# Padding rows filled by eight transfers, the first maxima turned inside the prologue, and three buffer fills moved to VectorE

## The chip, the cores and the metric

The kernel runs on one core of a Trainium2 chip. The metric is the device time of one execution in microseconds. Before the change the median of three runs is 1410.8 us (1410.33 to 1411.72). The trace that is read below comes from one more execution, taken by the hardware profiler.

## The reference, cut to what matters

Two layers of a language model over 2 x 1024 tokens of width 256. Only layer 0's start is touched by the change.

```python
h = take(quantised_table, x)                       # gather one row of 256 per token
h = h + attention0(layernorm(h))                   # 16 heads of width 16
h = h + experts0(layernorm(h))                     # 8 routed experts, top 2, and a shared one
h = h + chebyshev_attention1(layernorm(h))
h = h + experts1(layernorm(h))                     # 8 experts, top 2

def attention0(x):                                 # per batch and head
    s = q @ k.T / sqrt(16)
    m = max(s, axis=-1)                            # one maximum per query
    e = exp(s - m)
    return ((e @ v) / (sum(e) + 1e-8)) @ Wo.T + bo
```

## The kernel before

The program is a row of blocks: `stage_attention` (embedding, projections, attention of layer 0), `stage_router` and `stage_experts` of layer 0, `stage_chebyshev`, and a router and experts for layer 1. Inside a block each engine has its own list of instructions, in the order written, and semaphores tie them together. SP issues nearly all transfers, on one queue.

**The front** (`embed_qkv`). POOL fills three buffers (L258, L260: the columns of the staged values that hold ones and zeros; L262: `MP`, the buffer in which maxima are gathered before they are turned). Then it waits for the token ids and issues 16 indirect gathers of embedding rows (L265), four to a group. VectorE turns each group into `h` and normalises it; TensorE transposes and projects; the projections are split into three bf16 parts, written to DRAM (L241) and read back in another layout, 12 transfers of 128 KB per iteration (`load_operands`, L204).

**The attention** runs over eight iterations (`it`) of four heads. An iteration has two halves (`qb`) of 512 queries, a half 16 units (`u`). Scores are computed twice. First as "score blocks" (`score_block`, L595: 128 queries by 1024 keys, two matmuls), only to find each query's maximum: VectorE reduces a block (`row_max`, L549), and 16 blocks give the maxima of one half. POOL splits these 16 columns into three bf16 parts in `MP` (`max_parts`, L471 to L477), TensorE turns them (`turn_max`, L601), ScalarE keeps them (`keep_rows`, L511), and SP brings them into three extra rows of the query operand by way of DRAM (`max_rows`: L439 to DRAM, a wait for its landing, L441 back). Then `scores_t` (L626) computes the scores again, transposed, with the maximum already subtracted by those extra rows; ScalarE takes the exponential (L529) and `times_v` (L635) multiplies by the values. `scores_t` of a half's first unit waits for that half's rows of maxima.

The score blocks run `LEAD` = 26 ahead of the units. So a prologue computes blocks 0 to 25 before the first unit: each waits for the reduction of three blocks earlier, since three pairs of PSUM banks are used in turn. Behind the prologue stand the first turn (half 0), `scores_t` of unit 0, and the iterations. Inside an iteration the turn for the next half stands at unit 8, and the next half's first `scores_t` seven units behind it.

**SP's list in the attention.** After the front: the rows of maxima of half 0; the 4.6 MB load of `w1` for the experts (L446); the operands of iteration 2 (12 transfers, L204); then the **padding rows**: `rows0`, the buffer in DRAM into which tokens are sorted by expert, is filled whole with a padding row (39 tiles of 128 rows of 1088 bytes, 5304 KB, one transfer, L455), and a tile of `rows1` with the same row (L457); then the rows of maxima of halves 1 and 2. Each later iteration issues operands and then two rows of maxima. The router's POOL list waits for the padding (`pads_in`) before it does anything.

Of the kernel before, what the change touches and what calls it, by code (L numbers as in the profile page):

```python
# [27 lines left out]
P = 128  # L28
B, S, D = 2, 1024, 256
T = B * S  # L30
NT = T // P
KD = D // P
H, DH = 16, 16
HG = 4
NG = H // HG
NIT = B * NG
# [5 lines left out]
NRT = (TOP_K * T) // P + NE - 1  # L42
# [16 lines left out]
ROW = C_TO + NE  # L59
TRASH = P  # L60
# [18 lines left out]
K_PAD = K_J + P  # L79
# [28 lines left out]
def step_counter(engine, sem, start=0):  # L108

    count = [start]  # L110

    def link(ins):
        ins.then_inc(sem, 1)
        count[0] += 1
        engine.wait_ge(sem, count[0])

    return link
# [89 lines left out]
def embed_qkv(nc, mem, io, sem):  # L207
# [11 lines left out]
    filled, ones_in = sem("a_filled"), sem("a_ones_in")  # L219
# [35 lines left out]
        sp.wait_ge(part3, NP)  # L255

    def on_gpsimd(pool):
        nc.gpsimd.memset(mem.vst[:, :, :, :, DH:DH + 1], 1.0).then_inc(filled, 1)  # L258
        pool.wait_ge(filled, 1)
        nc.gpsimd.memset(mem.vst[:, :, :, :, DH + 1:32], 0.0).then_inc(filled, 1)  # L260
        pool.wait_ge(filled, 2)
        nc.gpsimd.memset(mem.MP[:, :, :], 0.0).then_inc(filled, 1)  # L262
        pool.wait_ge(ids_in, 16)
        for i in range(NT):
            nc.gpsimd.indirect_dma_start(  # L265
                out=emb[:, i, :], out_offset=None, in_=io["tok"],
                in_offset=bass.IndirectOffsetOnAxis(ap=mem.ids[:, i:i + 1].bitcast(U32), axis=0),
                bounds_check=VOCAB - 1, oob_is_err=False).then_inc(mem.back[i // 4], 16)

    def on_vector(dve):  # L270
        link = step_counter(dve, step)
        dve.wait_ge(const_in, 16)
        nc.vector.tensor_copy(mem.ident_bf[:, :], mem.ident)
        nc.vector.memset(mem.ones_bf[:, :], 1.0)
        nc.vector.memset(mem.zero_bf[:, :], 0.0)
        nc.vector.memset(mem.ones[:, :], 1.0)
        nc.vector.tensor_copy(mem.tri_bf[:, :], mem.const[:, K_TRI:K_TRI + P])

        def embed(c):

            g = slice(4 * c, 4 * c + 4)
            dve.wait_ge(mem.back[c], 64)
            nc.vector.tensor_scalar(sc2[:, g, :], emb[:, g, D:D + 2], 1e-8, 2.0, ALU.max, ALU.mult).then_inc(h_ready, 1)

            nc.vector.tensor_scalar(emb[:, g, 0:D], emb[:, g, 0:D], 0.0, 0.5, ALU.is_ge, ALU.subtract).then_inc(h_ready, 1)
            dve.wait_ge(h_ready, 3 * c + 2)

            nc.vector.tensor_tensor(
                mem.h[:, g, :].rearrange("p i (g c) -> p i g c", g=2),
                emb[:, g, 0:D].rearrange("p i (g c) -> p i g c", g=2),  # L290
                sc2[:, g, :, None].broadcast_to([P, 4, 2, P]), ALU.mult).then_inc(h_ready, 1)
            dve.wait_ge(h_ready, 3 * c + 3)

        def third_part(n):
            dve.wait_ge(part2, n + 1)
            nc.vector.tensor_tensor(parts[:, n % 4, 2, :], rest[:, n % 2, :], parts[:, n % 4, 1, :],
                                    ALU.subtract).then_inc(part3, 1)

        def split(n):
            dve.wait_ge(part1, n + 1)  # L300
            if n >= 2:
                dve.wait_ge(part3, n - 1)
            nc.vector.scalar_tensor_tensor(rest[:, n % 2, :], mem.ps[:, n % 4, :], 0.25 if (n // 2) % 2 == 0 else 1.0,
                                           parts[:, n % 4, 0, :], ALU.mult, ALU.subtract).then_inc(rest_ok, 1)
            if n >= 1:
                third_part(n - 1)

        def follow(c):

            for n in SPLITS[c]:  # L310
                split(n)

        norm_rows(nc, dve, link, mem, 0, embed, follow, xn_ready, ahead=0)
        third_part(NP - 1)
# [71 lines left out]
def stage_attention(nc, mem, io, sem):  # L386
# [10 lines left out]
    MH = HG * 4  # L397
    LEAD = MH + 10
    TURN_OUT, NORMALISE, TURN_MAX = 4, 5, 8
    QO, KO = mem.QO, mem.KO  # L400
    assert MH == UH
    front = embed_qkv(nc, mem, io, sem)
# [24 lines left out]
    def first_pair(n):  # L427

        return slice(2 * (n % 3), 2 * (n % 3) + 2)

    with nc.Block() as block:
        @block.sync
        def _(sp):
            def max_rows(G):
                it, qb = G // 2, G % 2
                sp.wait_ge(mt_kept, G + 1)
                if G >= 2:
                    sp.wait_ge(row_in[qb], 16 * (G // 2))
                sp.dma_start(mem.row_dram[qb], mem.mTs[0:48, qb, :]).then_inc(row_out, 16)  # L439
                sp.wait_ge(row_out, 16 * (G + 1))  # L440
                sp.dma_start(QO[KROWS:KMAX, it % 3, :, qb * N:(qb + 1) * N],  # L441
                             mem.row_dram[qb].rearrange("(a h q) p -> a h (q p)", a=3, h=HG)).then_inc(row_in[qb], 16)

            front["sync"](sp)
            max_rows(0)
            sp.dma_start(mem.w1, io["w1"].rearrange("e p n -> p e n")).then_inc(mem.experts_in, 16)  # L446
            for it in range(NIT):
                if it + 2 < NIT:
                    if it >= 1:
                        sp.wait_ge(pv_done, 2 * UH * it)  # L450
                    load_operands(sp, mem, it + 2)
                if it == 0:

                    pad = mem.const[:, None, K_PAD:K_PAD + ROW]
                    sp.dma_start(mem.rows[0].rearrange("(j p) c -> p j c", p=P),  # L455
                                 pad.broadcast_to([P, NRT, ROW])).then_inc(mem.pads_in, 16)
                    sp.dma_start(mem.rows[1][T:T + TRASH, :], mem.const[:, K_PAD:K_PAD + ROW]).then_inc(mem.pads_in, 16)  # L457
                for G in (2 * it + 1, 2 * it + 2):
                    if G < 2 * NIT:
                        max_rows(G)  # L460

        @block.gpsimd
        def _(pool):
# [123 lines left out]
        def _(pe):  # L587
# [11 lines left out]
            def turn_max(G, qb, bank):  # L599
                pe.wait_ge(mp_step, 4 * G + 4)  # L600
                nc.tensor.transpose(mem.ps[:, bank, 0:64].bitcast(BF16), mem.MP[:, qb, :],  # L601
                                    mem.ident_bf[:, :]).then_inc(mt_ready, 1)
# [81 lines left out]
            for n in range(LEAD):  # L684
                if n >= 3:
                    pe.wait_ge(ms_free, n - 2)
                score_block(n // MH, 0, n % MH, first_pair(n))
            turn_max(0, 0, 6)
            scores_t(0, 0, 0, 0)
            body(0, 0)  # L690
            with nc.tensor.Fori(0, 2) as r:
# [28 lines left out]
def stage_router(nc, mem, io, sem, layer):  # L720
# [41 lines left out]
    with nc.Block() as block:  # L762
# [40 lines left out]

        @block.gpsimd
        def _(pool):
            pool.wait_ge(mem.pads_in, 32)
            if layer == 0:

                pool.wait_ge(xn_ready, NT)
                pool.wait_ge(mem.experts_in, 16 * 5)  # L810
                nc.gpsimd.tensor_tensor(mem.h[:, :, :], mem.h[:, :, :],
                                        mem.b2[:, NE:NE + 1, :].broadcast_to([P, NT, D]), ALU.add).then_inc(s_bias, 1)
                pool.wait_ge(slots_ready, 1)
                for k in range(TOP_K):
                    for i in range(NT):
                        nc.gpsimd.indirect_dma_start(
                            out=rows, out_offset=bass.IndirectOffsetOnAxis(ap=mem.slots[:, k, i:i + 1].bitcast(U32), axis=0),
                            in_=mem.xw[:, i, :], in_offset=None,
                            bounds_check=NRT * P - 1, oob_is_err=False).then_inc(sent, 16)
                pool.wait_ge(sent, 16 * TOP_K * NT)  # L820
            else:


                pool.wait_ge(tile_known, 1)
                nc.gpsimd.tensor_tensor(marks[:, :, 0, :], at_tile,
                                        mem.const[:, K_TOK:K_TOK + 1, None].broadcast_to([P, NS, NRT]),
                                        ALU.mult).then_inc(marked, 1)
                for k in range(TOP_K):
                    nc.gpsimd.tensor_tensor(marks[:, k * NT:(k + 1) * NT, 1, :], at_tile[:, k * NT:(k + 1) * NT, :],
                                            mem.const[:, K_J + 1:K_J + 1 + NT, None].broadcast_to([P, NT, NRT]),  # L830
                                            ALU.mult).then_inc(marked, 1)

                pool.wait_ge(rows_out, 16)
                pool.wait_ge(ids_ready, 1)
                for j in range(4):
                    gather_rows(nc, mem, mem.row_ids[:, j:j + 1], j)
# [1155 lines left out]
```

## Time and profile before

| | |
|---|---|
| median of three runs | 1410.8 us |
| the profiled execution's own time | 1413.03 us |
| its span (first to last instruction) | 1411.2 us |
| TensorE busy | 1219.3 us (86%) |
| VectorE, ScalarE, POOL busy | 705.8, 491.0, 252.0 us |
| mean granted TensorE clock | 0.925 of full speed |

The profiled execution's time is 1.8 us more than its span and 2.2 us more than the median of the runs. Times in the rows count from the start of the span. A row of the timeline merges neighbouring instructions of one line: "x4" is four of them, and what stands in brackets is the engine's idle time ahead of the first, with what ended it.

### The profile page before, as it was taken

The page shows a single profiled execution, that of the slowest core. Times are in us where ns is not written, and L with a number is a line of the kernel's source. Part 1 is how long each engine was busy: PE and PEld are TensorE (multiplying, and loading weights), DVE is VectorE, ACT ScalarE, POOL GpSimd, SP SyncE. Part 2 cuts the span into 40 slices and gives each one's busy share as a digit, 9 for nine tenths or more (in the row PEclk, how much of TensorE's full clock was granted, in tenths as well). Part 3 has the DMA queues.
Part 4 walks back from the last instruction along what each step waited for, and adds up shares of the span by engine and source line. Part 5 has one row for each costly group of instructions (what it writes and reads, how often), then busy time and mean ns, then how long its engine had stood idle before and what let it go on. Part 6 is the DMA issues. An engine that isn't in the chain of part 4 may idle for free. (4 is left out here: it accounts for less than half of the span.)

```text
span 1411.2 us, 22052 instructions
## 1 busy us (share of the span) xinstructions
PE 1219.3 (86%) x7532; PEld 741.3 (53%) x7533; DVE 705.8 (50%) x1307; ACT 491.0 (35%) x958; POOL 252.0 (18%) x257
## 2 busy tenths in 40 slices
PE   4976899999999997879981969824999999999996
PEld 2511233322333253545540423514999999999995
DVE  6685688886888337236656668671111111111111
ACT  2514577766777742123321542311111111111110
POOL 5020000000000002722335000021222222222221
PEclk9958899999999998989995989956999999999999
DMA  4639033302300040222216000525667666766661
GB/s 119 181 100 307 15 41 47 47 6 44 47 2 3 1 162 1 111 73 81 86 50 226 0 1 1 194 84 207 224 210 234 225 205 212 235 221 205 217 233 24
DMA packets 57950, 165.15 MB, mean 117 GB/s; under 512 B 8433, under 2 KB 38321, under 8 KB 51603
## 3 DMA queue, kind: packets, MB, share of 16 engines
q1 hardware_dynamic: 46214, 142.89, 31.6%
q0 software_dynamic: 11664, 21.32, 6.8%
q8 instruction: 43, 0.70, 0.2%
q14 instruction: 29, 0.24, 0.1%
HBM read 133.90 MB, written 31.20 MB: 117 GB/s over the span
## 5 line engine op out<-in xcount | busy, mean ns | idle before, releaser
L549 DVE TENSOR_REDUCE NM<-banks 128x1 f32<-128x1024 f32 x256 | 300.6, 1218 | 86.7 <-PE banks L595 85.3
L529 ACT ACTIVATE arena<-banks 128x512 f32<-128x512 f32 x512 | 266.6, 603 | 119.7 <-PE banks L626 117.4
L1430 PE MATMUL banks<-arena 128*128 128x128 f32 x2496 | 287.5, 276 | 1.2 <-DVE arena L1371 1.2
L1430 PEld LDWEIGHTS banks<-arena 128*128 128x128 f32 x2496 | 284.3, 193 | 1.4 <-ACT arena L1323 1.4
L1456 PE MATMUL banks<-arena 128*128 x780 | 182.4, 381 | 2.5 <-DVE arena L1391 1.1
L1371 DVE TENSOR_TENSOR arena<-arena,banks 128x1024 f32<-128x1024 f32 x39 | 47.6, 1221 | 265.3 <-PE banks L1430 265.3
L626 PE MATMUL banks<-arena 99*128 99x512 bf16 x512 | 155.2, 389 | 25.9 <-DMA arena<-max_rows 22.9
L595 PE MATMUL banks<-arena 96*128 96x512 bf16 x512 | 171.6, 409 | 6.1 <-DMA arena<-qk_parts 3.4
L1456 PEld LDWEIGHTS banks<-arena 128*128 128x128 f32 x780 | 142.2, 190 | 21.4 <-issue 5.3
L635 PE MATMUL banks<-arena 128*32 128x512 f32 x1024 | 146.5, 612 | 0.0
L1323 ACT ACTIVATE arena<-banks 128x256 f32<-128x256 f32 x78 | 29.4, 377 | 290.7 <-PE banks L1411 290.1
L626 PEld LDWEIGHTS banks<-arena 99*128 99x128 bf16 x512 | 40.4, 98 | 154.5 <-DVE NM L549 74.6
L595 PEld LDWEIGHTS banks<-arena 96*128 96x128 bf16 x512 | 48.7, 99 | 113.1 <-ACT arena L529 44.5
L1316 ACT ACTIVATE arena<-banks 128x512 f32<-128x512 f32 x78 | 42.3, 594 | 130.6 <-PE banks L1430 130.6
L1114 POOL DMA_INDIRECT arena<-rows,next_ids x35 | 34.4, 984 | 295.0 <-DVE next_ids L1350 295.0
L174 PE MATMUL banks<-const,xw 128*128 128x128 f32 x128 | 24.4, 346 | 64.7 <-DVE xw L150 64.7
L1421 PE MATMUL banks<-arena 128*128 x156 | 75.3, 605 | 0.0
L1391 DVE TENSOR_SCALAR arena<-banks,arena 128x256 f32<-128x256 f32 x39 | 18.9, 484 | 104.0 <-PE banks L1456 104.0
L1272 POOL DMA_INDIRECT out_rows<-arena x39 | 61.8, 1585 | 48.8 <-DVE arena L1391 38.4
L1411 PE MATMUL banks<-const,arena 128*128 128x128 f32 x156 | 31.3, 284 | 31.0 <-PEq L762 29.8
L1255 POOL DMA_INDIRECT parts<-arena x39 | 37.8, 970 | 98.7 <-DVE arena L1391 98.7
L174 PEld LDWEIGHTS banks<-const,xw 128*128 128x128 f32 x128 | 18.6, 174 | 69.8 <-DVE xw L150 49.3
(187 smaller groups left out, 1135.3 us busy)
## 6 DMA issues: line engine op xcount, KB each, us to landing
arena<-in_gu SPq DMA_DIRECT2D x39, 2048.0 KB, 7.6
arena<-qk_parts SPq DMA_DIRECT2D x96, 128.0 KB, 5.9
arena<-in_dn SPq DMA_DIRECT2D x8, 1024.0 KB, 11.7
qk_parts<-arena SPq DMA_DIRECT2D x16, 384.0 KB, 3.1
rows<-const SPq DMA_DIRECT2D x1, 5304.0 KB, 30.7
arena<-rows SPq DMA_DIRECT2D x39, 136.0 KB, 2.1
arena<-in_w SPq DMA_DIRECT2D x1, 4608.0 KB, 16.2
arena<-parts SPq DMA_DIRECT2D x8, 512.0 KB, 7.8
```

What stands on the lines that cost most here:

```text
L174: ins = nc.tensor.transpose(mem.ps[:, bank(c) + k, (i % 4) * P:(i % 4 + 1) * P], source(i, k), mem.ident)
L529: nc.scalar.activation(mem.e[:, u % 4, j * N:(j + 1) * N], mem.ps[:, pair_of(unit_mod(s, qb, u)).start + j, :], ACT.Exp).then_inc(exp_done, 1)
L549: nc.vector.tensor_reduce(mem.NM[:, qb, mb:mb + 1], mem.ps[:, pair, :], AX.XY, ALU.max, negate=True).then_inc(ms_free, 1)
L595: ins = nc.tensor.matmul(mem.ps[:, pair.start + kh, :], QO[0:KROWS, s, hh, q0:q0 + P], KO[0:KROWS, s, hh, kh * N:(kh + 1) * N], start=True ...
L626: nc.tensor.matmul(mem.ps[:, bank + j, :], KO[0:KMAX, s, hh, kc * P:(kc + 1) * P], QO[0:KMAX, s, hh, qb * N:(qb + 1) * N], start=True, sto ...
L635: ins = nc.tensor.matmul(mem.ps[32 * hh:32 * hh + 32, 6 + qb, :], mem.vst[:, s, kc, hh, :], mem.e[:, u % 4, j * N:(j + 1) * N], start=(kc ...
L1272: nc.gpsimd.indirect_dma_start(out=acc, out_offset=bass.IndirectOffsetOnAxis(ap=meta[:, (s - LAG) % 4, NE:NE + 1].bitcast(U32), axis=0), i ...
L1316: ins = nc.scalar.activation(g[:, p, q * N:(q + 1) * N], mem.ps[:, GU[0] + q, :], ACT.Gelu)
L1371: nc.vector.tensor_tensor(hT[:, p, :, :].rearrange("p c t -> p (c t)"), g[:, p, :], mem.ps[:, GU[1]:GU[1] + 2, :].rearrange("p a b -> p (a ...
L1421: ins = nc.tensor.matmul(mem.ps[:, GU[p], :], xgT[:, p, k, :], w[:, k, :], start=(k == 0), stop=(k == KD - 1))
L1430: ins = nc.tensor.matmul(at, mem.gu[:, p, k, f * P:(f + 1) * P], xgT[:, p, k, :], start=(k == 0), stop=(k == KD - 1))
L1456: ins = nc.tensor.matmul(mem.ps[:, Y, 0:D], hT[:, p, c, :], w2[:, c, :], start=(c == 0), stop=(c == FT - 1))
```

## The change

Three edits. SP no longer fills the padding in one piece behind the operands of iteration 2; a new function `fill_rows(it)` fills 4 or 5 of the 39 tiles behind the two rows of maxima of each iteration, and the tile of `rows1` goes with the first. The first turn moves from behind the prologue to behind its block 20 (`FIRST_TURN` = 16 + 4). The three buffer fills move from POOL to the head of VectorE's list.

```diff
     def on_gpsimd(pool):
-        nc.gpsimd.memset(mem.vst[:, :, :, :, DH:DH + 1], 1.0).then_inc(filled, 1)
-        pool.wait_ge(filled, 1)
-        nc.gpsimd.memset(mem.vst[:, :, :, :, DH + 1:32], 0.0).then_inc(filled, 1)
-        pool.wait_ge(filled, 2)
-        nc.gpsimd.memset(mem.MP[:, :, :], 0.0).then_inc(filled, 1)
         pool.wait_ge(ids_in, 16)
...
     def on_vector(dve):
         link = step_counter(dve, step)
+        nc.vector.memset(mem.vst[:, :, :, :, DH:DH + 1], 1.0).then_inc(filled, 1)
+        nc.vector.memset(mem.vst[:, :, :, :, DH + 1:32], 0.0).then_inc(filled, 1)
+        nc.vector.memset(mem.MP[:, :, :], 0.0).then_inc(filled, 1)
         dve.wait_ge(const_in, 16)
...
+    FIRST_TURN = MH + 4
...
+            def fill_rows(it):
+
+                j0, j1 = it * NRT // NIT, (it + 1) * NRT // NIT
+                pad = mem.const[:, None, K_PAD:K_PAD + ROW]
+                sp.dma_start(mem.rows[0][j0 * P:j1 * P, :].rearrange("(j p) c -> p j c", p=P),
+                             pad.broadcast_to([P, j1 - j0, ROW])).then_inc(mem.pads_in, 16)
+                if it == 0:
+                    sp.dma_start(mem.rows[1][T:T + TRASH, :], mem.const[:, K_PAD:K_PAD + ROW]).then_inc(mem.pads_in, 16)
...
                     load_operands(sp, mem, it + 2)
-                if it == 0:
-
-                    pad = mem.const[:, None, K_PAD:K_PAD + ROW]
-                    sp.dma_start(mem.rows[0].rearrange("(j p) c -> p j c", p=P),
-                                 pad.broadcast_to([P, NRT, ROW])).then_inc(mem.pads_in, 16)
-                    sp.dma_start(mem.rows[1][T:T + TRASH, :], mem.const[:, K_PAD:K_PAD + ROW]).then_inc(mem.pads_in, 16)
                 for G in (2 * it + 1, 2 * it + 2):
                     if G < 2 * NIT:
                         max_rows(G)
+                fill_rows(it)
...
                 score_block(n // MH, 0, n % MH, first_pair(n))
-            turn_max(0, 0, 6)
+                if n == FIRST_TURN:
+                    turn_max(0, 0, 6)
...
-            pool.wait_ge(mem.pads_in, 32)
+            pool.wait_ge(mem.pads_in, 16 * (NIT + 1))
```

SP's list from the first rows of maxima to the operands of iteration 3, before:

```order
26 L439 DMA max_rows<-mTs 48x128
27 L441 DMA arena<-max_rows 3x4x512
28 L446 DMA arena<-in_w 128x9x1024
29 L204 DMA arena<-qk_parts 16x4x1024 x12
30 L455 DMA rows<-const 128x39x272
31 L457 DMA rows<-const 128x272
32 L439 DMA max_rows<-mTs 48x128
33 L441 DMA arena<-max_rows 3x4x512
34 L439 DMA max_rows<-mTs 48x128
35 L441 DMA arena<-max_rows 3x4x512
36 L204 DMA arena<-qk_parts 16x4x1024 x12
```

And the same stretch after the change:

```order
26 L438 DMA max_rows<-mTs 48x128
27 L440 DMA arena<-max_rows 3x4x512
28 L454 DMA arena<-in_w 128x9x1024
29 L204 DMA arena<-qk_parts 16x4x1024 x12
30 L438 DMA max_rows<-mTs 48x128
31 L440 DMA arena<-max_rows 3x4x512
32 L438 DMA max_rows<-mTs 48x128
33 L440 DMA arena<-max_rows 3x4x512
34 L447 DMA rows<-const 128x4x272
35 L450 DMA rows<-const 128x272
36 L204 DMA arena<-qk_parts 16x4x1024 x12
```

The rows of maxima of half 1 now stand directly behind the operands of iteration 2; four tiles of padding stand behind those of half 2.

TensorE's list from the prologue's blocks (two matmuls each, so x52 is 26 blocks) to the first units, before:

```order
22 L595 MATMUL banks<-arena 128x512 x52
23 L601 MATMUL banks<-ident_bf,MP 128x128
24 L626 MATMUL banks<-arena 128x512 x4
25 L595 MATMUL banks<-arena 128x512 x2
26 L626 MATMUL banks<-arena 128x512 x2
```

And after, where L598, L604 and L629 are the same three operations:

```order
22 L598 MATMUL banks<-arena 128x512 x42
23 L604 MATMUL banks<-ident_bf,MP 128x128
24 L598 MATMUL banks<-arena 128x512 x10
25 L629 MATMUL banks<-arena 128x512 x4
26 L598 MATMUL banks<-arena 128x512 x2
```

The turn now stands behind 21 blocks, with five blocks between it and the first `scores_t`.

## Rows read from the trace of the kernel before

**Rows 1.** Waits of TensorE, 0 to 400 us: us in total, times, longest.
```profile
PE banks L626 <- DMA arena<-max_rows: 22.9, 2, 18.7
```

**Rows 2.** Timeline of TensorE: start us, us, what; idle before in brackets.
```profile
103.41 1.89 PE L626 MATMUL banks<-arena 99*128 99x512 bf16 x4 [4.26 <-DMA arena<-max_rows]
...
123.27 0.60 PE L626 MATMUL banks<-arena 99*128 99x512 bf16 x2
...
126.22 0.61 PE L626 MATMUL banks<-arena 99*128 99x512 bf16 x2
...
145.92 1.03 PE L626 MATMUL banks<-arena 99*128 99x512 bf16 x2 [18.67 <-DMA arena<-max_rows]
...
153.41 0.61 PE L626 MATMUL banks<-arena 99*128 99x512 bf16 x2
```

**Rows 3.** Timeline of SP's queue, 99 to 144 us.
```profile
99.55 0.31 SPq L439 DMA_DIRECT2D max_rows<-mTs  x1
...
101.89 0.40 SPq L446 DMA_DIRECT2D arena<-in_w  x1
...
111.46 0.43 SPq L455 DMA_DIRECT2D rows<-const  x1
111.93 24.81 SPq L457 DMA_DIRECT2D rows<-const  x1
136.79 0.45 SPq L439 DMA_DIRECT2D max_rows<-mTs  x1
143.50 0.71 SPq L441 DMA_DIRECT2D arena<-max_rows  x1
```

**Rows 4.** Transfers issued 97 to 150 us: KB each, us to landing.
```profile
rows<-const SPq DMA_DIRECT2D x1, 5304.0 KB, 30.7
...
max_rows<-mTs SPq DMA_DIRECT2D x1, 12.0 KB, 6.7
```

**Rows 5.** Line L204, 90 to 150 us: issue ns min/median/max, first and last start.
```profile
L204 SPq DMA_DIRECT2D arena<-qk_parts x12: 426/682/1730, 102.3 to 110.7; - x12
...
DMA to landing us min/median/max: 15.7/16.7/17.3
```

**Rows 6.** Engines' busy time by stretch, then granted clock, DMA share and GB/s.
```profile
146.00:148.00 2.00, 2.00 (x8) 0.56 (x12) 0.15 (x1) 1.09 (x2) 0.00 (x0) 0.50 0.00 0
```

**Rows 7.** Timeline of VectorE and POOL in the prologue, 71 to 102 us.
```profile
71.86 29.49 DVE L549 TENSOR_REDUCE NM<-banks 128x1 f32<-128x1024 f32 x26
...
90.94 0.22 POOL L477 TENSOR_TENSOR MP<-mr,MP 128x16 bf16<-128x16 f32 x1
```

**Rows 8.** Timeline of the start, 0 to 13 us.
```profile
0.73 0.40 SPq L228 DMA_DIRECT2D ids<-in_ids  x1
...
3.38 1.21 POOL L265 DMA_INDIRECT arena<-in_tok,ids  x1 [0.67 <-issue]
...
4.63 0.23 DVE L273 CAST ident_bf<-const 128x128 bf16<-128x128 f32 x1 [4.50 <-DMA const<-in_const]
...
5.12 0.48 DVE L276 MEMSET ones<- 128x512 f32 x1
...
12.54 0.17 DVE L283 TENSOR_SCALAR arena<-arena 128x8 f32<-128x8 f32 x1 [6.59 <-DMA arena<-in_tok,ids]
```

**Rows 9.** The ids' transfer, and the first five gathers' us to landing.
```profile
ids<-in_ids SPq DMA_DIRECT2D x1, 8.0 KB, 1.7
...
DMA to landing us min/median/max: 3.8/5.0/6.6
```

**Rows 10.** Timeline of SP's queue in iteration 0's second half and behind it.
```profile
164.68 0.72 SPq L441 DMA_DIRECT2D arena<-max_rows  x1
174.68 5.48 SPq L204 DMA_DIRECT2D arena<-qk_parts  x12
```

**Rows 11.** TensorE where its loop of iterations turns back, 312 to 328 us.
```profile
318.99 1.03 PE L626 MATMUL banks<-arena 99*128 99x512 bf16 x2 [2.94 <-issue]
```

**Rows 12.** Waits of POOL in the whole span: us in total, times, longest.
```profile
POOL h L811 <- DVE xw L150: 67.8, 1, 67.8
```

## The prediction

> **What bounds the kernel now.** I began with TensorE, the busiest engine, and asked its view of waits what it waits for in the attention. One entry stands out: the transposed scores wait for rows of maxima, 22.9 us in two waits, the longer 18.7 [rows 1]. TensorE's timeline places both [rows 2]. The first lies between the prologue and unit 0 and ends at 103.41 after 4.26 us. The second lies where half 1 begins: it ends at 145.92 after 18.67 us, so it began at 127.25. Everything behind these waits hangs on TensorE, so a microsecond taken out of them should move all the rest of the program forward.
>
> Why is the second so long? SP's queue tells [rows 3]. The padding transfer is issued at 111.46, and the next issue, the small padding transfer, holds SP for 24.81 us, until 136.74. Only then, at 136.79, can SP issue the rows of maxima of half 1. Their first transfer then takes 6.7 us to land, where the padding itself lands 30.7 us after its issue, at 142.16 [rows 4]; the rows land at 136.79 + 6.7 = 143.49, SP issues the second transfer at 143.50, and TensorE starts 2.42 us later. So the padding does two things: it blocks SP, and it keeps the queue full ahead of the rows.
>
> What the wait costs is more than its length. The row at 126.22 is unit 15 of half 0, the one at 153.41 unit 3 of half 1: four units, or two pairs, later. A pair takes 126.22 - 123.27 = 2.95 us, so unhindered the latter would stand at 126.22 + 5.90 = 132.12 [rows 2]. The delay is 153.41 - 132.12 = 21.3 us: 18.67 of waiting and 2.6 because the granted clock behind it is 0.50, that is 1.2 GHz instead of 2.4 [rows 6].
>
> **The padding moved.** The rows of half 1 now stand right behind the operands of iteration 2. If they land in time, the whole 21.3 goes. But those operands are themselves late: the last is issued at 110.7 and lands 15.7 us later, at 126.4 [rows 5], since the 4.6 MB of `w1` goes ahead of them. With nothing else changed, rows that must follow them would come at about 126.4 + 2.42 = 128.8, over a microsecond after the need at 127.25. How much sooner they come hangs on the second edit.
>
> **The turn moved.** It stood behind block 25 and now stands behind block 20, five blocks sooner. The prologue is paced by VectorE: 26 reductions in 29.49 us without a gap, 1.134 each [rows 7]. Five blocks are 5.67 us. POOL has the maxima ready at 90.94 + 0.22 = 91.16, and block 20 cannot start before the 18th reduction ends, at 71.86 + 18 x 1.134 = 92.3, so the turn finds them there and holds no block back. A turn is one small matmul; the blocks keep three pairs of banks ahead of VectorE, which hides it. If that cover were gone it would cost some 0.5 us once.
>
> SP's first rows move from 99.55 to 93.9, and they reach TensorE at 103.41 - 5.67 = 97.7. The first unit then waits for something else: for the 25th reduction, at 71.86 + 25 x 1.134 = 100.2. **Gain 103.41 - 100.2 = 3.2 us**, not the whole 4.26 and not 5.67.
>
> The rest of the 5.67 goes to SP: `w1` and the operands behind it are issued 5.67 us sooner, so the last operand lands at 120.7. The rows of half 1 land between at once and 1.33 us later (the lag of 143.49 behind 142.16 in rows 4), and 2.42 us later TensorE may go: 123.1 to 124.5. The need is 127.25 - 3.2 = 124.05. So it is nearly a draw: **a residual wait of 0 to 0.5 us; I take 0.2**.
>
> That the small rows wait for the operands at all is the step that decides here. In the rows they did wait for the padding: 6.7 us to landing, and landed 1.33 behind it [rows 4]. The Trainium skill, "DMA: Bandwidth & Descriptors", section on queues, rings and completion order, has it so: an engine consumes its ring in order, and the increment of the semaphore lands only after all earlier writes of that engine. By that rule the rows could land together with the last operand and the residual would be nil, a sum 0.2 larger; if rows could overtake, likewise.
>
> **The eight fills.** The padding took from 126.4, when the operands had landed, to 142.16: 15.8 us for 39 tiles, 0.40 each, so a fill of five tiles is 2.0 us of queue. It stands behind both rows of an iteration and ahead of operands that are wanted an iteration later. The rows just ahead of a fill are issued at 164.68 and there by 167.1; they are wanted about one pair ahead of the iteration's end at 174.68, at about 171.7 [rows 10]. Slack 4.6 us: cost nothing. If that cover were gone, 2.0 each. Nor does the router notice: its POOL waits 67.8 us for VectorE's normalised rows, long after the last fill [rows 12].
>
> **The buffer fills.** On VectorE 512 elements take 0.48 us; the three fills are 1664 elements, 1.6 us, under the 4.50 us in which VectorE waits for the constants [rows 8]. Cost nothing; without that cover 1.6. On POOL the gathers could start when the ids have landed, 0.73 + 1.7 = 2.43 [rows 8, 9], instead of 3.38. Of that gap 0.67 is idle time that the fills do not explain and that may stay. So the gathers come 0.3 to 0.95 us sooner. VectorE starts on the first group at 12.54, but gathers take 3.8 to 6.6 us to land here, and transfers that share engines with the weights need not gain what their issue gains: 0 to 0.95. **I take 0.3**, near the lower end.
>
> **Sum.** 21.3 + 3.2 - 0.2 + 0.3 = 24.6 us. Against the profiled execution's own 1413.03 that gives 1388.4; this execution lies 2.2 above the median of the runs, so for the median 1410.8 - 24.6 = **1386.2 us**, 1.7% less. The behind-lying stages wait on TensorE and move as a whole. What a measurement here can tell from no change is about 0.2%, 2.8 us.
>
> **Rivals.** *The operands take the padding's place.* If `w1` and the operands move sooner only by the 3.2 us of the first unit, and not by 5.67, the last operand lands at 123.2, the rows are there at 125.6 to 126.9, and TensorE waits up to 2.9 us. A wait of 2.94 us elsewhere was enough for the pace to fall to half, 1.03 us for two matmuls [rows 11], so the 2.6 for the clock would come back too: 24.6 - 2.9 - 2.6 + 0.2 = 19.3, or 1391.5. For it speaks that the margin is nearly nil; against it that SP has nothing else ahead of `w1`.
>
> *More than the sum.* The first units after 103.41 run at half pace, 1.89 us for four matmuls. With a wait of one microsecond instead of 4.26 ahead of them, the clock may rise sooner, and with the gathers' 0.95 and no residual the sum reaches 27: 1384. Against it: the rows of half 1 still cannot come before 123.1.
>
> *The padding was not the cause.* If `w1` and operands alone held SP and the queue, only the turn's 3.2 and the gathers' 0.3 would come: 1407.3. Against it stand SP's 24.81 us in the padding's own issue and the 30.7 us.
>
> *Slower.* The place is the queue behind each iteration's rows. A fill that holds it for T us delays rows with 4.6 us of slack; seven iterations have rows in flight then, so the loss is 7 x (T - 4.6), and it eats the 24.6 when T passes 8.1. At T = 10 it is 37.8, or 1424. My T is 2.0, so this needs four times the price. The skill's page named above, in its section on bandwidth, does speak against small transfers: it asks for 1 MiB or more to reach three quarters of the peak, and a fill has 0.7. By it T would be an estimated 2.7 us at most, which is still below the slack.
>
> **Chances.** The forecast 0.76 (its own range 1384.8 to 1388.5); the operands in the padding's place 0.12 (1388.5 to 1392); more than the sum 0.07; the padding not the cause 0.02; slower 0.03. The range for 8 in 10 reaches from the case of more than the sum into the operands' case, most of which it holds: 1383.8 to 1391. Faster by over 0.2%: 0.76 + 0.12 + 0.07 + 0.02 = 0.97, less 0.01 for a loss that just eats the gain; within 0.2% 0.01; slower 0.03.
>
> **What will show it.** The first unit's scores at 99.6 to 100.5, with VectorE's reduction and not the rows as the end of the wait in front of them. A wait of under 1 us where half 1 begins, near 124, and full pace behind it. SP's rows of half 1 issued near 115 with some 6 us to landing, since they queue behind the operands. Each fill about 2 us on the queue and no new wait of TensorE where halves begin. VectorE's first embedding row 0 to 0.9 us sooner. Wrong would be: a wait of more than 2 us at half 1, with the clock at 0.50 behind it; or waits for rows in later iterations; or a stage behind the attention that takes longer than before.

## The result, and the profile after

The changed kernel takes 1386.9 us (median of four runs, 1385.2 to 1388.4) against 1411.3 before (with a fourth run added to the three): a ratio of 0.9841, 95% interval 0.9822 to 0.9859, or 24.4 us less. The forecast was 1386.2 in a range of 1383.8 to 1391. The profiled execution took 1388.36 in all, with a span of 1386.5; 1388.4 was forecast for it.

First the waits of TensorE in the first 400 us, which answer to [rows 1]: waited for, us in total, times, longest.

```profile
PE banks L629 <- issue: 2.7, 1, 2.7
PE banks L629 <- DVE NM L552: 1.3, 1, 1.3
```

L629 is `scores_t`, L626 before. No wait for rows of maxima is left. TensorE's timeline, beside [rows 2]: the turn, unit 0, unit 15 of half 0, and units 0 and 3 of half 1.

```profile
92.25 0.31 PE L604 MATMUL banks<-ident_bf,MP 128*128 128x128 bf16 x1
...
99.42 1.86 PE L629 MATMUL banks<-arena 99*128 99x512 bf16 x4 [1.32 <-DVE NM L552]
...
123.46 0.60 PE L629 MATMUL banks<-arena 99*128 99x512 bf16 x2
...
124.34 0.60 PE L629 MATMUL banks<-arena 99*128 99x512 bf16 x2
...
129.35 0.60 PE L629 MATMUL banks<-arena 99*128 99x512 bf16 x2
```

Unit 0 now waits for a reduction of VectorE and starts 3.99 us sooner. Half 1 begins at 124.34, in step and at full pace, where it began at 145.92; its unit 3 stands at 129.35 instead of 153.41, 24.06 us sooner. The reason is in SP's queue, beside [rows 3]:

```profile
92.96 0.31 SPq L438 DMA_DIRECT2D max_rows<-mTs  x1
...
95.28 0.40 SPq L454 DMA_DIRECT2D arena<-in_w  x1
95.73 8.92 SPq L204 DMA_DIRECT2D arena<-qk_parts  x12
115.13 0.32 SPq L438 DMA_DIRECT2D max_rows<-mTs  x1
119.91 0.72 SPq L440 DMA_DIRECT2D arena<-max_rows  x1
...
141.38 0.41 SPq L447 DMA_DIRECT2D rows<-const  x1
...
150.62 5.49 SPq L204 DMA_DIRECT2D arena<-qk_parts  x12
```

SP issues the rows of half 1 at 115.13 instead of 136.79. They still take 4.8 us to land, and the operands of iteration 2 ahead of them say why (line L204, beside [rows 5]: first and last issue and time to landing of all twelve, then of the last one by itself):

```profile
L204 SPq DMA_DIRECT2D arena<-qk_parts x12: 426/695/1331, 95.7 to 103.8; - x12
...
DMA to landing us min/median/max: 14.9/15.6/16.0
```
```profile
L204 SPq DMA_DIRECT2D arena<-qk_parts x1: 897/897/897, 103.8 to 103.8; - x1
...
DMA to landing us min/median/max: 15.9/15.9/15.9
```

The last operand lands at 103.8 + 15.9 = 119.7, the rows at 119.9, right behind it. The fills behind them are small (transfers issued 130 to 500 us):

```profile
rows<-const SPq DMA_DIRECT2D x7, 680.0 KB, 3.4
rows<-const SPq DMA_DIRECT2D x1, 544.0 KB, 3.1
```

And the start, beside [rows 8]: the fills on VectorE, the first gather on POOL, VectorE's first work on a gathered row, and the prologue's reductions [rows 7].

```profile
1.25 1.26 DVE L268 MEMSET arena<- 128x1440 f32 x1 [0.23 <-issue]
...
3.34 1.21 POOL L260 DMA_INDIRECT arena<-in_tok,ids  x1 [2.91 <-DMA ids<-in_ids]
...
12.36 0.17 DVE L281 TENSOR_SCALAR arena<-arena 128x8 f32<-128x8 f32 x1 [6.87 <-DMA arena<-in_tok,ids]
...
70.92 29.49 DVE L552 TENSOR_REDUCE NM<-banks 128x1 f32<-128x1024 f32 x26
```

The first gather comes 0.04 us sooner, although POOL no longer fills anything ahead of it. The ids land at 0.73 + 1.7 = 2.4 in both traces, and the gather starts 0.9 us later in both. What passes in these 0.9 us the profile does not show.

### The profile page after: what moved, and what is told of

The parts are those of the page before. It is cut to its first block and busy times, and to the rows that moved or that the text cites. A ratio compares the mean times of both kernels' runs of the same rounds, so it can differ in the third digit from the quotient of the medians.

```text
span 1386.5 us, 22059 instructions
## 1 busy us (share of the span) xinstructions
PE 1218.5 (88%) x7532; PEld 741.8 (53%) x7533; DVE 706.9 (51%) x1310; ACT 490.6 (35%) x958; POOL 251.3 (18%) x254
## 5 line engine op out<-in xcount | busy, mean ns | idle before, releaser
L598 PE MATMUL banks<-arena 96*128 96x512 bf16 x512 | 170.9, 407 | 4.1 <-ACT arena L331 1.1
L629 PE MATMUL banks<-arena 99*128 99x512 bf16 x512 | 154.0, 387 | 4.0 <-issue 2.7
L629 PEld LDWEIGHTS banks<-arena 99*128 99x128 bf16 x512 | 40.3, 98 | 132.1 <-DVE NM L552 75.0
L598 PEld LDWEIGHTS banks<-arena 96*128 96x128 bf16 x512 | 48.4, 99 | 110.9 <-ACT arena L532 45.9
```

The lines of the kernel that those rows point to most:

```text
L598: ins = nc.tensor.matmul(mem.ps[:, pair.start + kh, :], QO[0:KROWS, s, hh, q0:q0 + P], KO[0:KROWS, s, hh, kh * N:(kh + 1) * N], start=True ...
L629: nc.tensor.matmul(mem.ps[:, bank + j, :], KO[0:KMAX, s, hh, kc * P:(kc + 1) * P], QO[0:KMAX, s, hh, qb * N:(qb + 1) * N], start=True, sto ...
```

## The experiments

Three groups of four kernels, each with its own runs of the kernel before on the same chip. The traces are compared at landmarks: the first reduction of the prologue, the wait where half 1 begins, the half in which the loop of iterations turns back (the interval between two of SP's issues of rows of maxima, 23.6 us in the other halves), and the end of the attention (the router's first transfer). The medians are of 4 to 12 runs.

```
kernel           median  range            before   ratio, 95% interval      first   wait at  loop   attention
                 us      us               us                                red.    half 1   half   ends at
before           1411.3  1410.3 - 1413.3                                    71.86   18.67    29.67  509.45
the change       1386.9  1385.2 - 1388.4  1411.3   0.9841 (0.9822, 0.9859)  70.92   none     29.03  484.76
fills_only       1410.4  1406.9 - 1414.5  1410.0   1.0005 (0.9991, 1.0018)  71.86   16.81    27.87  507.00
turn_only        1405.2  1403.6 - 1407.0  1410.0   0.9969 (0.9959, 0.9979)  72.37   14.50    29.49  504.22
pads_only        1390.5  1386.9 - 1393.9  1410.0   0.9864 (0.9843, 0.9885)  70.53   1.24     29.70  488.61
after_again      1385.0  1383.6 - 1389.0  1410.0   0.9829 (0.9809, 0.9848)  70.21   none     29.38  484.87
one_piece        1389.1  1384.6 - 1390.3  1409.8   0.9841 (0.9815, 0.9867)  70.79   none     29.29  485.50
pads_w1late      1389.8  1385.0 - 1391.1  1409.8   0.9859 (0.9831, 0.9886)  70.83   none     26.17  484.43
fill_ahead       1389.7  1386.9 - 1392.7  1409.8   0.9853 (0.9827, 0.9879)  71.31   2.69     29.51  488.39
lead24_w1late    1382.9  1382.5 - 1388.0  1409.8   0.9821 (0.9794, 0.9848)  71.68   none     26.50  480.81
after_third      1385.3  1382.5 - 1390.5  1411.2   0.9821 (0.9797, 0.9844)  69.84   none     27.73  481.46
lead24_again     1385.9  1382.0 - 1387.1  1411.2   0.9811 (0.9795, 0.9826)  72.19   none     28.01  482.65
unrolled         1387.4  1386.9 - 1388.6  1411.2   0.9832 (0.9819, 0.9846)  70.72   0.42     24.05  484.89
lead24_unrolled  1387.1  1385.1 - 1387.4  1411.2   0.9822 (0.9808, 0.9835)  73.00   none     24.05  484.90
```

**The parts alone.** Each kernel of the first group but the last has one of the three edits.

*pads_only.* The padding's edit alone; the three fills stay on POOL, and the turn stays behind block 25 (against the changed kernel, the fills' lines left out):

```diff
                 score_block(n // MH, 0, n % MH, first_pair(n))
-                if n == FIRST_TURN:
-                    turn_max(0, 0, 6)
+            turn_max(0, 0, 6)
```

> Only the padding is moved (eight fills behind the rows of maxima); the first turn stays behind block 25 and the buffer fills stay on POOL. My theory: the 21.3 us of the long wait go, but w1 and the operands now start 5.67 us later than with the turn moved, so the operands land near 125.3 (15.6 us behind their issue at 102 to 111, as in the trace of the change), the rows of half 1 reach TensorE near 128.9 and the need is 127.25: a wait of 1 to 2.5 us where half 1 begins. Time 1411 - 21.3 + 1.7 = 1391.5, or 1394 if the clock falls in that wait. Rival (the padding alone was the cause, the turn helps only its own wait): no wait at half 1, 1390.

TensorE's timeline:

```profile
102.18 1.89 PE L631 MATMUL banks<-arena 99*128 99x512 bf16 x4 [4.34 <-DMA arena<-max_rows]
127.76 0.61 PE L631 MATMUL banks<-arena 99*128 99x512 bf16 x2 [1.24 <-DMA arena<-max_rows]
```

19.5 us by the medians. The wait at half 1 is there, 1.24 us, and two matmuls behind it take 0.61 us, so the clock held. That is the theory's case in its mechanism: the padding alone leaves the rows behind `w1` and the operands.

*turn_only.* The turn's edit alone, in the kernel before:

```diff
                 score_block(n // MH, 0, n % MH, first_pair(n))
-            turn_max(0, 0, 6)
+                if n == MH + 4:
+                    turn_max(0, 0, 6)
```

> Only the first turn is moved; the padding stays in one piece behind the operands. My theory: unit 0 starts 3 us sooner, and since w1, operands and padding are all issued 5.67 us sooner, the long wait also ends 5.67 us sooner, near 140.2, and is about 2.5 us shorter or equal in cost: 5.7 us in all, 1405.5. Rival (the two waits are independent): only the 3.2 us of the first wait, 1408.

SP's queue and TensorE's timeline:

```profile
106.49 25.33 SPq L457 DMA_DIRECT2D rows<-const  x1
...
131.86 0.45 SPq L439 DMA_DIRECT2D max_rows<-mTs  x1
```
```profile
100.87 1.87 PE L626 MATMUL banks<-arena 99*128 99x512 bf16 x4 [1.31 <-DVE NM L549]
141.08 1.04 PE L626 MATMUL banks<-arena 99*128 99x512 bf16 x2 [14.50 <-DMA arena<-max_rows]
```

Although the first reduction came 0.51 later than before, the long wait ends 4.84 us sooner (141.08 against 145.92): 5.35 together, near the 5.67 of the theory and not the 3.2 of the rival. By the medians the gain is 4.7 us, 0.21% to 0.41%; the rival's 3.2 would be just inside that interval, so it is the trace that decides. Moving the turn moves SP's whole queue.

*fills_only.* The three `memset` lines moved from POOL to VectorE in the kernel before.

> Only the three buffer fills are moved from POOL to VectorE. My theory after the trace of the change, where the first gather came 0.04 us sooner: nothing, 1411 within 0.5 us, first gather between 3.3 and 3.4 and the first reduction of the prologue within 0.3 us of 71.86. Rival (the fills gave the 0.94 us by which the prologue's reductions came sooner): 1410.1, first reduction near 70.9.

```profile
3.31 1.21 POOL L260 DMA_INDIRECT arena<-in_tok,ids  x1 [2.88 <-DMA ids<-in_ids]
```

POOL's first gather at 3.31, the first reduction at 71.86 as before, 1.0005 in time: nothing. The 0.94 us by which the changed kernel's prologue begins sooner are not from here.

*after_again* is the changed kernel once more.

> The changed kernel once more, unaltered, beside the three parts on the same chip. 1386.9 as before, with runs from 1385 to 1388.5. If the parts add up: the gains of the three kernels with one part each, plus the residual wait of the padding alone, give this kernel's gain of 24.4. Theory for the spread of 3 us: the granted clock's rise after unit 0 or the store of the projections' parts comes at another time, to be read from this trace; rival: the spread lies behind the attention.

The gains of the three medians, 19.5 + 4.7 - 0.4 = 23.8, and the 1.24 us of wait that only the padding alone has, make 25.0: this group's own 1410.0 - 1385.0. That they meet so closely is partly luck: the interval of the 19.5 alone reaches from 16.2 to 22.1, and the 4.7 hold what the moved turn takes off the long wait, which the padding's move removes anyway. The spread of the runs of *after_again* is 5.4 us. Its trace starts half 1 in step as the first did.

**What in the padding's place counts.** The second group varies where the padding and `w1` stand.

*one_piece.*

```diff
-                j0, j1 = it * NRT // NIT, (it + 1) * NRT // NIT
+                if it > 0:
+                    return
+                j0, j1 = 0, NRT
...
-            pool.wait_ge(mem.pads_in, 16 * (NIT + 1))
+            pool.wait_ge(mem.pads_in, 32)
```

> The changed kernel, but the padding in one piece behind the rows of half 2 instead of eight pieces. My theory (what mattered is that the padding no longer stands ahead of the rows of half 1; the splitting matters only by what a piece blocks): the piece is issued near 141.4, moves from 143 to 159, holds SP in the small padding transfer behind it until about 153.5, and pushes the operands of iteration 3 back to land near 169 to 170; the rows of half 3 land behind them, near 171, and reach TensorE at 173 against a need near 172.2: a wait of 0 to 1.5 us, time 1385 to 1387.5. Rival (splitting was needed): SP is held about 24.8 us as before, the operands go out until 175 and the rows reach TensorE near 181: a wait of 9 us with the clock lost, 1397.

SP's queue:

```profile
141.85 0.41 SPq L449 DMA_DIRECT2D rows<-const  x1
142.30 11.53 SPq L452 DMA_DIRECT2D rows<-const  x1
153.87 8.10 SPq L204 DMA_DIRECT2D arena<-qk_parts  x12
163.49 0.32 SPq L438 DMA_DIRECT2D max_rows<-mTs  x1
170.15 0.71 SPq L440 DMA_DIRECT2D arena<-max_rows  x1
```

SP is held 11.53 us, until 153.83, as the theory had it. The rows of half 3 take 6.7 us to land, and yet TensorE waits for none: it begins half 3 in step at 172.52, 2.37 us behind SP's second issue, and where it does wait for rows, in these traces, it starts 2.3 to 2.5 us behind that issue. So nothing is to spare there. The attention ends at 485.50, within a microsecond of the change, and the time is level with it within what the runs can tell. So the eight pieces were not needed: one piece behind the rows of half 2 does.

*fill_ahead.*

```diff
+                fill_rows(it)
                 for G in (2 * it + 1, 2 * it + 2):
                     if G < 2 * NIT:
                         max_rows(G)
-                fill_rows(it)
```

> The changed kernel, but each fill stands ahead of its iteration's two rows of maxima, behind the operands. My theory (a fill is 2 us of queue, so its place hardly matters): half 1's rows come 2 us later, near 124.5, against a need of 124.3 to 124.7; a wait of 0 to 0.8 us there, none later, 1385 to 1387. Rival (the order behind the rows is what counts, any padding ahead of rows holds SP): waits of several us at half 1 with the clock lost, 1390 or more.

SP's queue and TensorE's timeline:

```profile
105.27 0.44 SPq L447 DMA_DIRECT2D rows<-const  x1
105.75 4.28 SPq L450 DMA_DIRECT2D rows<-const  x1
114.14 0.33 SPq L438 DMA_DIRECT2D max_rows<-mTs  x1
123.79 0.71 SPq L440 DMA_DIRECT2D arena<-max_rows  x1
```
```profile
126.20 0.60 PE L629 MATMUL banks<-arena 99*128 99x512 bf16 x2 [2.69 <-DMA arena<-max_rows]
...
128.99 1.03 PE L629 MATMUL banks<-arena 99*128 99x512 bf16 x2
```

At half 1 the rival was right about the effect. The rows take 9.65 us to land and TensorE waits 2.69, more than my 0.8. The first two matmuls behind the wait still take 0.60 us, but then the clock falls: the pair at 128.99 takes 1.03, at a granted clock of 0.50. From half 1's start to the next rows of maxima pass 142.48 - 126.20 = 16.28 us, where the changed kernel has 139.19 - 124.34 = 14.85, so the clock costs 1.4 us more. SP's hold is not the reason: its 4.28 us end at 110.03, and the rows are issued at 114.14. The fill of five tiles took its 2 us of queue, as I had counted: the last operand landed at 104.5 + 17.1 = 121.6 and the rows 2.2 us later. What I had missed is that operands can land later, here 1.9 us later than in the first trace of the changed kernel, and that half 1 can want its rows sooner, here at 126.20 - 2.69 = 123.51. No later half waits. So the order behind the rows is worth some 4 us at half 1 and nothing anywhere else.

*pads_w1late.* As *pads_only*, and against the changed kernel:

```diff
             max_rows(0)
-            sp.dma_start(mem.w1, io["w1"].rearrange("e p n -> p e n")).then_inc(mem.experts_in, 16)
...
                         max_rows(G)
+                    if G == 1:
+                        sp.dma_start(mem.w1, io["w1"].rearrange("e p n -> p e n")).then_inc(mem.experts_in, 16)
```

> Only the padding is moved (turn behind block 25, fills on POOL), and besides the 4.6 MB load of w1 stands behind the rows of half 1 instead of ahead of the operands. My theory (the 1.24 us that remained with the padding alone are the queue of w1 and operands): no wait where half 1 begins, the rows' first transfer lands 1.4 us after its issue, time 1 us under the padding alone, 1389. Rival (the rows' own way takes that long): the 1.2 us stay, 1390.5.

```profile
117.80 0.31 SPq L440 DMA_DIRECT2D max_rows<-mTs  x1
119.21 0.71 SPq L442 DMA_DIRECT2D arena<-max_rows  x1
```

The rows land 1.4 us after their issue and TensorE does not wait: what remained with the padding alone came from `w1` ahead of the operands. By time, 0.7 us, inside the spread of the runs.

**Looking for more.** *lead24_w1late* is the changed kernel with `w1` late as above and

```diff
-    LEAD = MH + 10
-    TURN_OUT, NORMALISE, TURN_MAX = 4, 5, 8
+    LEAD = MH + 8
+    TURN_OUT, NORMALISE, TURN_MAX = 4, 5, 10
```

> The changed kernel with a prologue two blocks shorter (LEAD 24 instead of 26), the turn two units later in each half (unit 10 instead of 8, since the maxima are complete two units later) and w1 behind the rows of half 1. My theory: the first unit starts after 22 to 24 reductions instead of 25, the rows of maxima still have some 2 us of slack in each half; the two blocks move into the last units, 0.3 us: 2 us in all, 1383. Rival (the turn at unit 10 leaves the rows too little time): a wait of TensorE at each of the fifteen halves, over 1390.

1382.9 us, and no wait for rows but the 1.26 us ahead of unit 0, which looked like a gain. So it ran again beside the changed kernel:

> The changed kernel a third time, as the measure for the three beside it: 1385 to 1387, with the half of iteration 4 in which the loop turns back 29 us long when the clock falls there, 26 when it does not, against 23.6 for the others.

> The kernel with the shorter prologue and w1 later, again, beside the changed kernel on the same chip. My theory: 1 to 2 us under it, by the prologue's 24 reductions instead of 26. Rival: the 1382.9 of its first run came from the half with the loop's end (26.5 us in that trace), and it is level with the changed kernel.

1385.9 against 1385.3: level, as the rival had it. Its reason covers half of the 3.0 us between the two medians: the loop half took 26.50 us in the first trace and 28.01 in the second. And here the prologue began at 72.19 and not at 69.84, so that its 24 reductions ended as late as the other's 26.

The changed kernel now has three traces, which show where its executions differ. From the first to the third the attention's end moves by 3.30 us: 1.08 because the prologue begins sooner, 0.80 because the clock rises sooner behind unit 0, and 1.30 in the half with the loop's end. The stages behind the attention take 901.7 to 902.1 us in all three.

*unrolled* and *lead24_unrolled* write the iterations out for every engine (TensorE has a loop of its own, which goes in the same way):

```diff
-        body(0, 0)
-        with engine.Fori(0, 2) as r:
-            for s in (1, 2, 3):
-                body(3 * r + s, s % 3)
-        body(NIT - 1, (NIT - 1) % 3, last=True)
+        for it in range(NIT):
+            body(it, it % 3, last=(it == NIT - 1))
...
```

> The changed kernel with the eight iterations written out for all engines, no loop. My theory of the spread of 3 us between executions: it is the half in which TensorE's loop turns back, 26 to 29.7 us in the traces so far. Without a loop every half is 23.6 us, the time falls by 2.6 to 6 to 1380 to 1383, and the runs lie closer together. Rival (the idle time there is code coming in, and straight code pays the same or more): a wait of TensorE for issue in each iteration, 1385 or more.

> Both together: shorter prologue, w1 behind the rows of half 1, no loop. If both add up: 1379 to 1382. If one of them is nothing: level with the better of the two.

The long half is gone, and the five runs lie within 1.7 us instead of the 8.0 of *after_third*, which speaks for the loop's end as one source of the spread; the three traces above show two more. But the time is not lower: the halves now take 24.05 us where the loop's take 23.57. Beside the changed kernel's first trace the thirteen other intervals lose 5.6 us together, where the one with the loop's end gains 5.0. Nor does the shorter prologue add anything. None of these versions beats the changed kernel by more than the runs can tell.

## Why the prediction was right, and where its steps were not

**The long wait (21.3 us): right.** The padding held SP and the queue; with it gone from there, unit 3 of half 1 stands where the full pace puts it (123.46 + 5.90 = 129.36, measured 129.35). *turn_only* and *pads_only* show the cause from both sides.

**The turn (3.2 us): right.** Unit 0 starts 3.99 us sooner; of that 0.94 is the prologue's earlier beginning, and 3.05 the turn. VectorE's reduction ends the wait, as forecast. The other half of that step, that SP's queue moves 5.67 us, was right too: its first rows went from 99.55 to 92.96, 6.59, less 0.94.

**The residual wait (0.2 us): none in this trace, from a row that I misread.** For the last operand of the kernel before I took the shortest of the twelve times to landing, 15.7 us, and so 126.4. Its own time was 16.9:

```profile
L204 SPq DMA_DIRECT2D arena<-qk_parts x1: 719/719/719, 110.7 to 110.7; - x1
...
DMA to landing us min/median/max: 16.9/16.9/16.9
```

So it landed at 127.6, and by the prediction's own step it should land at 127.6 - 5.67 = 121.9 after the change, or 121.0 with the prologue's 0.94. It landed at 119.7, because the operands took 14.9 to 16.0 us this time. That is not the padding's absence behind them: in *after_again*, the same kernel, they took 15.5 to 17.5. My 120.7 was near by luck.

That the rows wait for the operands, the step that decides, was right, and more sharply than I had it. In six traces without padding between them (the three of the changed kernel, *pads_only*, *one_piece*, *unrolled*) the rows land 0.1 to 0.2 us behind the last operand, the lower end of my 0 to 1.33. The Trainium skill's rule in "DMA: Bandwidth & Descriptors", on queues, rings and completion order, that an increment lands only after the earlier writes of its engine, agrees with these traces: the rows came with the last operand. With a load ahead of them they took 4.8 to 9.65 us to land, and 1.4 us with `w1` out of the way.

The rows were there at 119.91 + 2.42 = 122.3 against a need of 124.34: 2.0 us to spare. In the second and third trace of the kernel it was 1.1 and 0.2, and in *unrolled*, with the same lists up to there, an operand took 18.3 us and TensorE waited 0.42. So it is a near draw, as forecast, and the spread of the operands' landing and of the clock's rise decides it. Where the operands do take the padding's place, the rival that I gave 0.12, is to be seen in *pads_only*, at 1.24 us and without loss of the clock.

**The buffer fills (0.3 us): wrong in its reason.** I took 0.67 us of idle time ahead of the first gather for a cost that might partly go, and let the rest of 0.95 count as the fills'. The first gather moved by 0.04 us: with or without the fills it starts 0.9 us behind the landing of the ids, so the fills and the idle time behind them lay inside a wait that was there anyway. This step should have been 0.

**What the sum had not.** The prologue began 0.94 us sooner, the clock rose 6.6 us behind unit 0 instead of 3.8, which cost 1.2 us at half pace, and the loop's half was 0.64 shorter. Together with 21.3 + 3.05 that is 24.7, the shift of the attention's end from 509.45 to 484.76. That the forecast of 24.6 came so near is luck in part: these three, none of them forecast, nearly cancel here, and in the third trace of the same kernel the shift is 509.45 - 481.46 = 28.0. By the medians the three groups of runs of the change gained 24.4, 25.0 and 25.9 us. The stages behind the attention moved as a whole (span less by 24.7).

The prologue's 0.94 did not come with the gathers: at 60 us the changed kernel's trace is still 0.96 us behind (VectorE's split L301 at 60.74, L303 before at 59.78). It came in the last steps ahead of the prologue, where ScalarE waits for the stores of the projections' parts to DRAM (L241); these land sooner. Those issued between 57 and 68 us, before and after:

```profile
L241 SPq DMA_DIRECT2D qk_parts<-arena x5: 376/426/436, 57.3 to 67.1; - x5
...
DMA to landing us min/median/max: 4.2/7.3/8.2
```
```profile
L241 SPq DMA_DIRECT2D qk_parts<-arena x5: 376/427/427, 58.3 to 67.2; - x5
...
DMA to landing us min/median/max: 3.9/5.2/5.8
```

Why they land sooner is open.

**The eight fills (nothing): right.** No half waits behind a fill; a fill lands 3.4 us after its issue. Its price rested on the misread 126.4: from 127.6 to 142.16 the padding took 14.6 us, 0.37 a tile and not 0.40, and five tiles held the rows back 2.2 us in *fill_ahead*. The estimate of 2.7 us "at most" was no upper bound, since a fill is smaller than the transfers whose share of the peak it used. The splitting itself brought nothing either, which the prediction had not asked.

## What to carry to other kernels

A large transfer that nobody waits for still costs what stands behind it in its queue: look at what is issued next on the same engine, and how long that issue itself takes (24.81 us here). Move it behind the urgent small transfer, and check what else then stands ahead of that one; here `w1` and the operands would have kept 1.2 us. When an instruction that triggers transfers moves earlier, its gain is read in two places: at the engine that waits, where another wait may take over, and in the whole queue behind it.

## What the runs showed of the hardware

The pace behind the prologue comes back after different times, also in the same code. The granted clock of a stretch, in the changed kernel:

```profile
104.00:106.00 2.00, 2.00 (x9) 0.13 (x2) 1.11 (x1) 0.00 (x0) 0.00 (x0) 0.50 1.06 420
106.00:108.00 2.00, 2.00 (x12) 0.74 (x14) 1.13 (x1) 1.78 (x4) 0.00 (x0) 1.00 1.00 399
```

It is 0.50, or 1.2 GHz, and then 1.00, or 2.4 GHz; it rises 6.6 us behind unit 0. By the same view in finer stretches it was 7.9 and 4.8 in the second and third trace of this kernel, 3.8 before the change, 5.0 with the padding alone, 6.7 with the fills alone, 7.9 with the turn alone.

Where the loop turns back, TensorE idles 2.5 to 2.9 us in every trace with a loop. In most the clock falls there, in two it did not:

```profile
294.65 1.03 PE L629 MATMUL banks<-arena 99*128 99x512 bf16 x2 [2.66 <-issue]
```
```profile
297.13 0.60 PE L632 MATMUL banks<-arena 99*128 99x512 bf16 x2 [2.54 <-issue]
```

The first is the changed kernel's trace, the second that of *pads_w1late*: 1.03 and 0.60 us for two matmuls, and halves of 29.03 and 26.17 us. That is about 3 us between these two traces. Among the three traces of the changed kernel itself the half takes 27.73 to 29.38 us.

Two things stay open. One is why straight code takes 24.05 us a half and the loop's 23.57; the changed kernel's own iteration 0, which stands ahead of the loop, has 24.06 (139.19 - 115.13). The other is why the prologue begins anywhere from 69.8 to 73.0 us. The three traces with the padding in its old place begin at 71.86 to 72.37, the eight with it moved and 26 blocks at 69.84 to 71.31, the three with 24 blocks at 71.68 to 73.00; so it may go with the kernel and not only with the execution, and no run here separates the two.
